# A graph attention kernel: a bound on two of five gathers, a first stage by chunks, and loads issued ahead

## The chip, the cores and the metric

The kernel runs on one core of a Trainium2 chip. The metric is device time in microseconds (us) of one execution, lower is better. Engines are named as in the profile: PE (TensorE matmul), PEld (its weight load), DVE (VectorE), ACT (ScalarE), POOL (GpSimd), SP (SyncE, which issues most DMAs). A reader sees `SPq` or `POOLq` where the engine's queue issues something.

## The reference, cut to what matters

N = 6250 nodes of D = 256, E = 206250 edges sorted by destination, 8 heads of C = 32, edge attributes of 64. Everything is float32.

```python
xn = layernorm(x)
q = (xn @ Wq.T + bq).reshape(N, 8, 32)          # k, v with Wk, Wv in the same way
e = (edge_attr @ We.T).reshape(-1, 8, 32)
k_e, v_e = k[src] + e, v[src] + e
alpha = sum(q[dst] * k_e, -1) / sqrt(32)        # softmax over the edges of a destination
out = segment_sum(v_e * softmax(alpha), dst)
h = gate(out, xn @ Wskip.T + bskip)             # then layernorm, GELU feed-forward, layernorm
x = x + that
x = x + shared_mlp(layernorm(x)) + top2_of_4_experts(layernorm(x))
```

## The kernel before, in words

All of it is one function, `build()`, in three stages, each a block in which every engine runs a program of its own and the engines wait for each other on semaphores. Line numbers are those of the kernel before.

**First stage.** The 6272 padded rows are 49 blocks of 128, taken as seven chunks of seven. SP loads the first destination of each row of 128 edges (`firsts`, L198), the seven chunks of x (L200), then the weights (L201 to L207), then copies the source list in device memory (L208, L209), then loads the second half of the bias `bkv` (L211). DVE looks at all 49 blocks (`bn_stats`, L321) with a count of edge rows between chunks (`count_rows`, L314), forms mean and variance of all blocks at once (L37 to L43), waits for `rstd` from ACT (L383 to L385, Ln and Exp), normalizes chunk by chunk (L340), counts the gathered rows of destinations (L357), and from then on empties k and v out of PSUM with the bias added (`rows_out`, L349). PE transposes (L423), makes q (L445) and k, v (L431; three PSUM buffers). Rows of k and v, 512 floats together, are stored to `kv_rows` in device memory (L234). POOL gathers seven sets of destination rows (`drow`, L257) and builds constants (L267, L274, L293). The offsets at which the edges of each group of nodes start come out of the two counts: they pass through device memory (L225, L227) into `offs`.

**Second stage.** Eight nodes make an oct; two octs, 16 nodes, make a pair with 320 edge slots each; eight pairs make a block of 128 nodes, and there are 49 blocks, 392 pairs. Each pair's edges are gathered from `kv_rows` by their source index: five indirect DMAs of 128 rows x 2 KB, issued by POOL (`gather`, L602). Tiles 0 and 1 belong to the first oct, tiles 3 and 4 to the second, and tile 2 has 64 rows of each, for which DVE joins two halves of index columns (`join_indices`, L650 and L651) into `srcg`. An oct's slots beyond its own edges hold edges of the next octs; they are gathered all the same, and a mask in the scores (L659, L862) removes them. SP loads indices (L534, L535; eight pairs ahead) and edge attributes (L542, L544); POOL gathers six pairs ahead into eight slots `F`. PE transposes k (L849), forms scores (L859, L862), and sums v by weight (L876). The order of the work is written out by hand, and the loop repeats it block by block.

**Third stage.** Skip projection, gate, layer norms, feed-forward and experts, by 13 parts of up to four blocks. SP issues ten small loads (`ws_landed`, L1167), two of normalized rows, then the other weights; DVE waits for all ten before its first sum (L1215), PE as well, before L1464.

The pieces that set the order in the code:

```python
for j in range(GA):                              # POOL, second stage
    pool.wait_ge(idx_ready, 2 * (j + 1))
    gather(j)
...
dve.wait_ge(rstd_done, 2)                        # DVE, first stage
normalize(0)
...
dve.wait_ge(rows_gathered, 16 * BC)
...
dve.wait_ge(bias_landed, 32)
for i in range(N7):
    rows_out(i)
```

Of the kernel before, what the change touches and what calls it, by code (L numbers as in the profile page):

```python
# [22 lines left out]
I32 = mybir.dt.int32  # L23
# [5 lines left out]
P = 128  # L29
# [16 lines left out]
def build(nc, a, out):  # L46
# [42 lines left out]
    BC = -(-(NO + 1) // P)  # L89
    xn_d = nc.dram_tensor("xn_rows", [NP, D], F32, kind="Internal").ap()  # L90
# [27 lines left out]
    with top:  # L118
# [13 lines left out]

        mid = ExitStack()
        with mid:
# [5 lines left out]
            WeP = sbt(mid, "WeP", [P, HR, 2 * C])  # L140
            sel_ready = sem("sel_ready")

            with ExitStack() as s1:
# [7 lines left out]
                lnv = sbt(s1, "lnv", [P, NB])  # L151
                rstd = sbt(s1, "rstd", [P, NB])
                epsc = sbt(s1, "epsc", [P, 1])
# [15 lines left out]
                srow = sbt(s1, "srow", [1, BC * P], I32)  # L169
                srowf = sbt(s1, "srowf", [1, BC * P])  # L170
# [12 lines left out]
                stats_done, rstd_done, xn_ready = sem("stats_done"), sem("rstd_done"), sem("xn_ready")  # L183
# [10 lines left out]

                with nc.Block() as block:
                    @block.sync
                    def _(sp):
                        sp.dma_start(firsts[:, :], a["dst_first"].partition_broadcast(P)).then_inc(first_landed, 16)  # L198
                        for i in range(N7):
                            sp.dma_start(U[:, i * W7:(i + 1) * W7, 0:D], x_d[:, i * W7:(i + 1) * W7, :]).then_inc(x_landed[i], 16)  # L200
                        sp.dma_start(bk_d.rearrange("(d o) -> d o", o=1), a["W3"][:, DE:DE + 1]).then_inc(bk_stored, 16)  # L201
# [4 lines left out]
                        sp.dma_start(Wkv[:, :, D:KV], wv).then_inc(wv_landed, 16)  # L206
                        sp.dma_start(bkv[:, D:KV], a["bv"].partition_broadcast(P)).then_inc(bias_landed, 16)  # L207
                        sp.dma_start(src_d[HP:], a["src"]).then_inc(src_stored, 16)  # L208
                        sp.dma_start(src_d[0:HP], a["src"][0:HP]).then_inc(src_stored, 16)  # L209
# [14 lines left out]
                        sp.wait_ge(start_ready, 1)  # L224
                        sp.dma_start(bound_d.rearrange("(c p) -> p c", p=P), starti[:, :]).then_inc(bounds_stored, 16)  # L225
                        sp.wait_ge(bounds_stored, 16)
                        sp.dma_start(srow[:, :], bound_d.rearrange("(a n) -> a n", a=1)).then_inc(bounds_landed, 16)  # L227
                        for i in range(N7):
                            sp.wait_ge(q_emptied, (i + 1) * Q7)
                            sp.dma_start(q_v[:, :, i * W7 * P:(i + 1) * W7 * P], qs[i % 2][:, :, :]).then_inc(q_stored[i % 2], 16)  # L230
                            if i == 0:
                                sp.dma_start(q_v[:, :, NP:NP + P], qs[0][:, :, 0:P]).then_inc(q_stored[0], 16)
                            sp.wait_ge(kv_emptied, (i + 1) * W7)
                            sp.dma_start(kv_v[:, i * W7:(i + 1) * W7, :], kvs[i % 2][:, :, :]).then_inc(kv_stored[i % 2], 16)  # L234
                            if i + 2 < N7:
                                store_xn(i + 2)
                        for i in range(2):
                            n = len(range(i, N7, 2))
                            if n:
                                sp.wait_ge(xn_stored[i], 16 * n)  # L240
                                sp.wait_ge(q_stored[i], 16 * (n + (i == 0)))
                                sp.wait_ge(kv_stored[i], 16 * n)
                        sp.wait_ge(wep_landed, 16 * KD)
                        sp.wait_ge(src_stored, 32)

                    @block.gpsimd
                    def _(pool):
# [7 lines left out]
                        pool.wait_ge(rowi_ready, 1)  # L255
                        for c in range(BC):
                            pool.indirect_dma_start(  # L257
                                out=drow[:, c, :], out_offset=None, in_=dst_rows,
                                in_offset=bass.IndirectOffsetOnAxis(ap=rowi[:, c:c + 1], axis=0),
                            ).then_inc(rows_gathered, 16)  # L260
# [10 lines left out]
                        for c in range(KD):  # L271
                            for o in range(2):
                                for n in range(ON):
# [3 lines left out]
                                        pattern=[[-ON, HR]], channel_multiplier=1))  # L277
                        chp.step(pool.memset(hmask[:, :], 1.0))
# [7 lines left out]
                                           allow_small_or_imprecise_dtypes=True))  # L286
                        for i in range(2):
                            chp.step(pool.memset(G3[i][:, :, :, :], 0.0))
                            for o in range(2):
                                for h in range(HR):  # L290
                                    for c in range(KD):
# [3 lines left out]
                                                                    channel_multiplier=1))  # L295
                        pool.sem_inc(sel_ready, 1)

                        pool.wait_ge(rows_gathered, 16 * BC)
                        for i in range(N7):
                            pool.wait_ge(xn_ready, (i + 1) * W7)  # L300
                            pool.memset(U[:, i * W7:(i + 1) * W7, :], 0.0).then_inc(U_cleared, 1)
# [3 lines left out]
                    def _(dve):  # L305
                        ch = Chain(dve, "dve1")
                        ch.step(dve.memset(epsc[:, :], LN_EPS))
# [3 lines left out]
                        dve.wait_ge(first_landed, 16)  # L311
# [5 lines left out]
                        c0 = 0  # L317
                        for i in range(N7):
# [3 lines left out]
                            if c0 < BC:  # L322
                                count_rows(c0)
                                c0 += 1
                        for c in range(c0, BC):
                            count_rows(c)
                        ch.step(dve.tensor_scalar(cnt[:, :], cnt[:, :], -1.0, 0.0, ALU.add, ALU.max))
                        ch.step(dve.tensor_copy(rowi[:, :], cnt[:, :]))
                        dve.sem_inc(rowi_ready, 1)
                        dve.wait_ge(tiles_seen, NB)  # L330
                        mean_and_var(dve, ch, stats, mean, var, D)
                        dve.sem_inc(stats_done, 1)

                        def normalize(i):
                            if i >= 2:
# [15 lines left out]
                        dve.wait_ge(rstd_done, 2)  # L351
                        normalize(0)
                        if N7 > 1:
                            normalize(1)
                        dve.wait_ge(rows_gathered, 16 * BC)
                        for c in range(BC):
                            ch.step(dve.tensor_scalar(hits2[:, :], drow[:, c, :], bval[:, c:c + 1], 0.0, ALU.is_lt, ALU.add,  # L357
                                                      accum_out=cnt2[:, c:c + 1]))
                        ch.step(dve.scalar_tensor_tensor(out=cnt[:, :], in0=cnt[:, :], scalar=float(P), in1=cnt2[:, :],
                                                         op0=ALU.mult, op1=ALU.add))  # L360
                        dve.tensor_copy(starti[:, :], cnt[:, :]).then_inc(start_ready, 1)
                        dve.wait_ge(bias_landed, 32)
                        for i in range(N7):
                            rows_out(i)
                            if i + 2 < N7:
                                normalize(i + 2)
                            if i == 0:
                                dve.wait_ge(bounds_landed, 16)
                                ch.step(dve.tensor_copy(srowf[:, :], srow[:, :]))
                                ch.step(dve.tensor_sub(lens[:, :], srowf[:, 1:NO + 1], srowf[:, 0:NO]))  # L370
                                ch.step(dve.tensor_reduce(mlen[:, :], lens[:, :], AX.X, ALU.max))
                                ch.step(dve.tensor_scalar(passes[:, :], mlen[:, :], 1.0, None, ALU.max))
                                ch.step(dve.tensor_scalar(offs[:, 0:NO], srowf[:, 0:NO], float(E), None, ALU.min))

                    @block.scalar
                    def _(act):
# [5 lines left out]
                        act.wait_ge(stats_done, 1)  # L382
                        act.activation(lnv[:, :], var[:, :], ACT.Ln, bias=epsc[:, 0:1]).then_inc(rstd_done, 1)  # L383
                        act.wait_ge(rstd_done, 1)
                        act.activation(rstd[:, :], lnv[:, :], ACT.Exp, scale=-0.5).then_inc(rstd_done, 1)  # L385
# [68 lines left out]
            with ExitStack() as s2:  # L454
                F = [sbt(s2, f"F{i}", [P, T, FP]) for i in range(GB)]
                F3 = [sbt(s2, f"F3{i}", [P, CH]) for i in range(SLOTS)]
                srci = [sbt(s2, f"srci{i}", [P, 2 * KB], I32) for i in range(GB)]
                srcg = [sbt(s2, f"srcg{i}", [P, 1], I32) for i in range(GB)]
# [40 lines left out]
                idx_landed = [sem(f"idx_landed{i}") for i in range(GB)]  # L499
                f3_landed = [sem(f"f3_landed{i}") for i in range(SLOTS)]  # L500
# [1115 lines left out]
```

## Time and profile before

| what | value |
|---|---|
| median of 3 runs | 3575.0 us (3574.94 to 3579.41) |
| profiled execution, its own time | 3579.6 us |
| its span | 3577.9 us |
| busy share of the span | PE 93%, PEld 55%, DVE 53%, ACT 49%, POOL 56% |
| mean granted clock of PE | 0.982 |
| gathers (`L602`) in all | 1592 + 398, 1990 |
| bytes by the queue of POOL's DMAs | 522.25 MB in 159424 packets |
| bytes by the other DMA queue | 148.51 MB in 486464 packets |

The span is cut by stages at 184.5 us (last k and v rows emptied), 226, 2715 and 2770 us. Times in a timeline count from the span's start. A busy time is that of the named engine alone; engines overlap, so busy times don't add up to the span. In a row of lines, `x1567 | 1514.4, 966` says 1567 instructions, 1514.4 us together, 966 ns each; what follows the second bar is the time that the engine stood idle just before them, with what ended it.

### The profile page before, as it was taken

Reading aid. Unit: us, or ns where it says so; the run is one execution under the profiler, and the core shown is the slowest. Engines: PE = TensorE matmul, PEld = TensorE weight load, DVE = VectorE, ACT = ScalarE, POOL = GpSimd, SP = SyncE. Lnnn points to the kernel's source line nnn. Section 1 sums busy time; section 2 is a strip of 40 time slices with the busy share of each in tenths; the row PEclk is TensorE's granted clock in tenths of the full one; section 3 lists DMA queues with packets and bytes.
Section 4 is the critical chain, followed back from the end, with each engine's and each line's share of the span. In section 5 each row is a group of like instructions: output and inputs, shape, how many; then the busy total and the mean of one; then the engine's idle time right before and its main releaser. Section 6 shows DMA issues by size and latency. Waiting matters only on the chain. (4 is left out here: it accounts for less than half of the span.)

```text
span 3577.9 us, 74106 instructions
## 1 busy us (share of the span) xinstructions
PE 3328.7 (93%) x21766; PEld 1953.5 (55%) x21766; DVE 1894.8 (53%) x5189; ACT 1758.9 (49%) x5019; POOL 1992.5 (56%) x2143
## 2 busy tenths in 40 slices
PE   5969999999999999999999999999995899999998
PEld 2435555555555555555555555555553556565565
DVE  6334444444444444444444444444444677777764
ACT  2236555555555555555555555555552232332322
POOL 3067777777777777777777777777772000000000
PEclk9979999999999999999999999999996999999998
DMA  6578888888888888888888888888886000000000
GB/s 184 193 212 244 241 244 242 242 243 244 243 240 240 244 241 243 242 239 245 242 243 242 243 243 243 243 241 241 244 235 180 18 29 19 29 24 24 21 18 18
DMA packets 645948, 671.50 MB, mean 188 GB/s; under 512 B 409748, under 2 KB 509822, under 8 KB 645872
## 3 DMA queue, kind: packets, MB, share of 16 engines
q0 software_dynamic: 159424, 522.25, 46.2%
q1 hardware_dynamic: 486464, 148.51, 19.3%
q8 instruction: 30, 0.49, 0.1%
q14 instruction: 30, 0.25, 0.0%
HBM read 638.25 MB, written 33.05 MB: 188 GB/s over the span
## 5 line engine op out<-in xcount | busy, mean ns | idle before, releaser
L602 POOL DMA_INDIRECT F<-kv_rows,srci x1592 | 1538.1, 966 | 530.2 <-issue 457.7
L876 PE MATMUL pZ<-F,PT 128*64 128x320 f32 x4704 | 757.8, 441 | 0.0
L849 PE MATMUL ring<-ident,F 128*128 128x128 f32 x3954 | 662.2, 282 | 100.3 <-DMA F<-kv_rows,srci 98.0
L849 PEld LDWEIGHTS ring<-ident,F 128*128 128x128 f32 x3954 | 440.3, 141 | 344.8 <-issue 243.5
L770 ACT ACTIVATE FT<-ring 128x512 f32<-128x512 f32 (+1 forms) x1186 | 578.5, 524 | 75.6 <-PE ring L849 67.3
L797 ACT ACTIVATE Zs<-pZ 32x128 f32<-32x128 f32 x1568 | 421.1, 269 | 362.4 <-PE pZ L876 333.7
L671 DVE COPY PT<-pPT 128x384 f32<-128x384 f32 x393 | 219.1, 557 | 681.1 <-PE pPT L869 659.7
L776 ACT ACTIVATE Pw<-pS,nMn 128x384 f32<-128x384 f32 x394 | 229.0, 581 | 589.8 <-DVE nMn L666 575.5
L876 PEld LDWEIGHTS pZ<-F,PT 128*64 128x64 f32 x4704 | 348.4, 136 | 231.2 <-issue 41.7
L1198 POOL TENSOR_TENSOR rs<-vr,half 128x4 f32<-128x4 f32 (+2 forms) x39 | 37.9, 973 | 768.5 <-DVEq L1234 768.5
L602 POOL DMA_INDIRECT F<-kv_rows,srcg x398 | 376.5, 946 | 121.3 <-issue 121.0
L665 DVE TENSOR_REDUCE nmx<-pS 128x1 f32<-128x384 f32 x394 | 219.7, 558 | 323.2 <-PE pS L862 318.8
L859 PE MATMUL pS<-FT,qh 128*32 128x320 f32 x3152 | 294.9, 446 | 9.0 <-issue 9.0
L862 PE MATMUL pS<-F,G 80*64 80x320 f32 x1576 | 300.2, 459 | 0.0
L882 PEld LDWEIGHTS pM<-ident,F 64*128 64x128 f32 x1965 | 150.9, 138 | 193.1 <-issue 193.1
L659 DVE TENSOR_SCALAR F<-F,nid 16x640 f32<-16x640 int32 x395 | 224.0, 567 | 23.5 <-DMA F<-in_edge_attrT 5.8
L869 PE MATMUL pPT<-ident,Pw 128*128 128x128 f32 x1179 | 214.7, 291 | 0.0
L882 PE MATMUL pM<-ident,F 64*128 64x64 f32 x1965 | 204.7, 232 | 0.0
L862 PEld LDWEIGHTS pS<-F,G 80*64 80x64 f32 x1576 | 78.1, 135 | 205.3 <-issue 205.3
L1473 PE MATMUL hid<-rT,W1T 128*128 128x512 f32 (+2 forms) x416 | 181.9, 591 | 7.8 <-ACT h L1418 7.2
L1480 PE MATMUL nat<-W2T,h 128*128 128x256 f32 x784 | 171.6, 379 | 0.7 <-ACT h L1418 0.7
L782 ACT ACTIVATE F<-pM 128x320 f32<-128x320 f32 x393 | 169.6, 431 | 0.0
(204 smaller groups left out, 3875.4 us busy)
## 6 DMA issues: line engine op xcount, KB each, us to landing
F<-in_edge_attrT SPq DMA_DIRECT2D x792, 80.0 KB
F<-kv_rows,srci POOLq DMA_INDIRECT x1592
F<-in_dst SPq DMA_DIRECT2D x792, 20.0 KB
srci<-src_front SPq DMA_DIRECT2D x800, 1.5 KB
kv_rows<-kvs SPq DMA_DIRECT2D x7, 1792.0 KB, 6.4
qb<-q_cols SPq DMA_DIRECT2D x100, 64.0 KB
F<-kv_rows,srcg POOLq DMA_INDIRECT x398
U<-in_x SPq DMA_DIRECT2D x7, 896.0 KB, 10.9
```

Source lines behind the costliest of these rows:

```text
L602: pool.indirect_dma_start(out=F[s][:, t, 0:KV], out_offset=None, in_=kv_d, in_offset=bass.IndirectOffsetOnAxis(ap=idx, axis=0),).then_inc( ...
L659: dve.tensor_scalar(F3[j][DE:K3, :], F3[j][DE:K3, :].bitcast(I32), nid[DE:K3, c], None, ALU.not_equal).then_inc(neq_done, 1)
L665: ch.step(dve.tensor_reduce(nmx[:, j:j + 1], pS[:, 0:SW], AX.X, ALU.max, negate=True))
L671: dve.tensor_copy(PT[:, :, :], pPT[:, 0:SW].rearrange("p (t r) -> p t r", r=P)).then_inc(pt_emptied, 1)
L770: act.activation(FT[j % 2][:, :, t0 * P:t1 * P], ring[n % 2][:, 0:KD * w].rearrange("p (k e) -> p k e", e=w), ACT.Copy).then_inc(ring_empt ...
L776: act.activation(Pw[j % 2][:, :], pS[:, 0:SW], ACT.Exp, bias=nMn[:, j:j + 1], accum_out=lsum[:, j:j + 1]).then_inc(p_done, 1)
L797: act.activation(Zs[r:r + C, 0:P], pZ[r:r + C, c * P:(c + 1) * P], ACT.Copy).then_inc(z_out, 1)
L849: m = pe.transpose(ring[n % 2][:, k * w + (t - t0) * P:k * w + (t - t0 + 1) * P], F[j][:, t, k * P:(k + 1) * P], ident[:, :])
L859: pe.matmul(pS[r:r + C, o * HP:o * HP + OW], qh[half][:, c, g + o, :], FT[j % 2][:, c, o * OW:(o + 1) * OW], start=True, stop=False)
L862: m = pe.matmul(pS[o * HP:(o + 1) * HP, o * HP:o * HP + OW], G3[half][0:K3, g + o, :, :].rearrange("p c r -> p (c r)"), F3[s][0:K3, o * OW ...
L876: m = pe.matmul(pZ[rows, 0:ZW], PT[:, t, rows], F[s][:, o * TO + t, D:FP], start=(t == 0), stop=(t == KB - 1))
L882: m = pe.transpose(pM[:, t * DE:(t + 1) * DE], F3[s][0:DE, t * P:(t + 1) * P], ident[0:DE, 0:DE])
```

## The change

Four parts.

**1. Two bounded gathers.** Tiles 2 and 4 of each pair get an upper bound: an index above it transfers no row, and the destination keeps what it has. DVE's joins write the indices of both tiles, three instructions for a pair in place of two: an index of a slot behind its oct's end becomes a large number. POOL builds the slots' positions `posb`, and DVE the octs' lengths `lenb`, scaled, in the first stage; both tiles of all eight slots `F` are set to zero once. POOL's program has one register move more ahead of each bounded gather.

```diff
+            CUT_TILES = (KB - 1, T - 1)
...
+            def join_indices(dve, j, first, value):
...
+                for rows, n, col, o in ((slice(0, HP), 0, KB - 1, 0), (slice(HP, P), 0, KB, 1), (slice(0, P), 1, 2 * KB - 1, 1)):
+                    dve.scalar_tensor_tensor(out=srcg[j][rows, n:n + 1], in0=posb[rows, col:col + 1], scalar=lenb[rows, first(o)],
+                                             in1=srci[j][rows, col:col + 1], op0=ALU.subtract, op1=ALU.max).then_inc(idx_ready, 1)
...
-                            dve.tensor_copy(srcg[j][0:HP, :], srci[j][0:HP, KB - 1:KB]).then_inc(idx_ready, 1)
-                            dve.tensor_copy(srcg[j][HP:P, :], srci[j][HP:P, KB:KB + 1]).then_inc(idx_ready, 1)
...
+                                if t in CUT_TILES:
+                                    n = CUT_TILES.index(t)
+                                    pool.indirect_dma_start(
+                                        out=F[s][:, t, 0:KV], out_offset=None, in_=kv_d,
+                                        in_offset=bass.IndirectOffsetOnAxis(ap=srcg[s][:, n:n + 1], axis=0),
+                                        bounds_check=NP - 1, oob_is_err=False,
+                                    ).then_inc(gathered[s], 16)
...
+                                dve.memset(F[s][:, KB - 1:T:T - KB, 0:KV], 0.0).then_inc(rows_blank, 1)
```

POOL's order of the gathers of one pair in the loop. Before:

```order
L620 ISA
L602 DMA F<-kv_rows,srci 128x512 x2
L602 DMA F<-kv_rows,srcg 128x512
L602 DMA F<-kv_rows,srci 128x512 x2
L617 REGISTER_ALU
```

With the change (L710 is a bounded gather, L717 one as before):

```order
L736 ISA
L717 DMA F<-kv_rows,srci 128x512 x2
L710 DMA F<-kv_rows,srcg 128x512
L717 DMA F<-kv_rows,srci 128x512
L710 DMA F<-kv_rows,srcg 128x512
L733 REGISTER_ALU
```

The five tiles stand in the same order; the third and the fifth are bounded and take their indices from `srcg`.

**2. The first stage by chunks.** Mean, variance, `rstd` and the normalizing now follow each chunk's look, and `rstd` is a power taken on POOL (L346 of the change) in place of ACT's Ln and Exp. The counts of edge rows lie between the emptied tiles of chunks 0 and 1, POOL's `drow` gathers between its two builds of `G3`, the counts of these in chunk 3, and the bounds' way through device memory behind chunk 3. The copy of the source list stands behind the first two stores of normalized rows. The last store of k and v is two, of five blocks and of two.

SP's first DMAs before (`U<-in_x` is a chunk of x, `in_WvT` the weights of v):

```order
L198 DMA firsts<-in_dst_first 128x1617
L200 DMA U<-in_x 128x7x256 x7
L201 DMA bk_row<-in_W 256x1
L202 DMA Wk<-in_Wk 128x2x256
L203 DMA WqT<-in_WqT 128x2x256
L204 DMA bq<-in_bq 128x2
L206 DMA Wkv<-in_WvT 128x2x256
L207 DMA bkv<-in_bv 128x256
L208 DMA src_front<-in_src 16x12936
L209 DMA src_front<-in_src 16x4
L211 DMA bkv<-bk_row 128x256
```

With the change:

```order
L269 DMA U<-in_x 128x7x256
L272 DMA bk_row<-in_W 256x1
L273 DMA Wk<-in_Wk 128x2x256
L274 DMA WqT<-in_WqT 128x2x256
L275 DMA bq<-in_bq 128x2
L277 DMA Wkv<-in_WvT 128x2x256
L269 DMA U<-in_x 128x7x256
L280 DMA bkv<-in_bv 128x256
L281 DMA firsts<-in_dst_first 128x1617
L269 DMA U<-in_x 128x7x256 x5
L285 DMA bkv<-bk_row 128x256
```

The first chunk of x and the weights stand first; the copies of the source list are no longer ahead of the bias.

DVE in the first stage, with the change, from the third chunk's look to the first emptied tiles (L436 is `bn_stats`, L455 empties a tile, L424 counts edge rows); before, `BN_STATS` of all seven chunks stands ahead of the first such tile:

```order
L436 BN_STATS stats<-U 128x6 x7
L37 TENSOR_TENSOR mean<-stats 128x7
L38 TENSOR_TENSOR var<-mean 128x7
L39 SCALAR_TENSOR_TENSOR var<-var,stats 128x7
L40 TENSOR_TENSOR var<-var,stats 128x7
L41 TENSOR_SCALAR var<-var 128x7
L42 TENSOR_TENSOR mean<-stats 128x7
L43 TENSOR_SCALAR mean<-mean 128x7
L430 TENSOR_SCALAR var<-var 128x7
L455 TENSOR_TENSOR kvs<-pkv,bkv 128x512 x2
L424 TENSOR_SCALAR hits,cnt<-firsts,bval 128x1617
L455 TENSOR_TENSOR kvs<-pkv,bkv 128x512 x2
```

Two chunks are looked at and normalized ahead of these rows; the third is looked at just before the first tile is emptied.

**3. First indices.** The index loads of the first eight pairs are issued by SP behind chunk 4's stores of the first stage, and the joins of the first seven pairs by DVE ahead of the last chunk's tiles. The second stage opens with the clearing of two slots, a semaphore, and the gathers; SP opens it with q, the edge weights and edges.

```diff
+                            if i == I_INDEX:
+                                sp.wait_ge(src_stored, 32)
+                                sp.wait_ge(offs_ready, 1)
+                                at = starts(0, 2 * AHEAD)
+                                for j in range(AHEAD):
+                                    load_indices(sp, at[2 * j], at[2 * j + 1], j)
...
+                            if i == N7 - 1:
+                                dve.wait_ge(sel_ready, 1)
+                                for j in range(AHEAD - 1):
+                                    join_indices(dve, j, lambda o: slice(2 * j + o, 2 * j + o + 1), IDX)
                             rows_out(i)
```

**4. The last stage's first loads.** SP issues six of the ten loads and the first normalized rows at the end of the second stage's program (`load_first`), into tiles of their own. The four of the layer norms' scales and biases have a semaphore of their own, for which DVE waits where they are first used (L1290 before).

```diff
+                        load_first(sp)
...
-                    dve.wait_ge(ws_landed, 16 * NW3S)
+                    dve.wait_ge(ws_landed, 16 * (NW3S - 4))
...
+                        if p == 0:
+                            dve.wait_ge(ln_landed, 64)
```

## Rows read from the trace of the kernel before

**Rows 1.** Windows: from:to, length, busy us of each engine, granted clock, DMA share.

```profile
0.00:184.50 184.50, 141.70 (x410) 69.10 (x410) 87.57 (x193) 41.78 (x85) 39.52 (x111) 1.00 0.55 183
...
226.00:2715.00 2489.00, 2384.70 (x18426) 1386.52 (x18418) 1195.30 (x3476) 1458.60 (x4459) 1890.36 (x1965) 1.00 0.86 242
...
2770.00:3577.90 807.90, 769.78 (x2796) 474.75 (x2796) 573.21 (x1424) 247.32 (x448) 37.05 (x38) 0.98 0.07 22
```

**Rows 2.** Waits of POOL in the loop (total us, times, longest).

```profile
POOL F L602 <- issue: 569.6, 1869, 0.3
```

**Rows 3.** Lines of POOL in the loop: busy us, mean ns of one, idle before.

```profile
L602 POOL DMA_INDIRECT F<-kv_rows,srci x1567 | 1514.4, 966 | 477.5 <-issue 450.4 <-DVE srcg L651 21.6 <-PE pZ L876 5.2
L602 POOL DMA_INDIRECT F<-kv_rows,srcg x392 | 370.8, 946 | 119.5 <-issue 119.1 <-DVE srcg L651 0.3
```

**Rows 4.** PE: its longest wait in the loop, then timeline, one block early on.

```profile
PE ring L849 <- DMA F<-kv_rows,srci: 93.5, 148, 4.3
...
235.27 0.60 PE L849 MATMUL ring<-ident,F 128*128 128x128 f32 x4
...
282.83 0.60 PE L849 MATMUL ring<-ident,F 128*128 128x128 f32 x4
```

**Rows 5.** POOL before the loop: lines, then timeline of the first short-row gather.

```profile
L257 POOL DMA_INDIRECT drow<-in_dst,rowi x7 | 7.0, 998 | 38.6 <-DVEq L329 36.8 <-issue 1.8
L274 POOL TENSOR_SCALAR_AFFINE_SELECT selh<-selh 128x4 f32<-128x4 f32 x32 | 6.1, 190 | 5.0 <-POOL selh L274 0.5
...
38.53 1.16 POOL L257 DMA_INDIRECT drow<-in_dst,rowi  x1 [36.81 <-DVEq L329]
```

**Rows 6.** Timeline of POOL and DVE in one pair: start, duration.

```profile
1000.79 0.76 DVE L677 TENSOR_TENSOR qh<-qb,hmask 128x256 f32<-128x256 f32 x2
1001.19 1.19 POOL L602 DMA_INDIRECT F<-kv_rows,srci  x1 [0.30 <-issue]
...
1005.19 0.94 POOL L602 DMA_INDIRECT F<-kv_rows,srci  x1 [0.30 <-issue]
...
1005.73 0.16 DVE L666 TENSOR_TENSOR nMn<-nmx,nMo 128x1 f32<-128x1 f32 x1
```

**Rows 7.** Timeline of the first stage.

```profile
8.23 2.38 DVE L321 BATCH_NORM_STATS2 stats<-U 128x6 f32<-128x256 f32 x7 [6.77 <-DMA U<-in_x]
10.54 1.88 DVE L314 TENSOR_SCALAR_CACHE_REDUCE hits<-firsts,bval 128x1617 f32<-128x1617 int32 x1
...
21.81 0.59 SPq L209 DMA_DIRECT2D src_front<-in_src  x1
...
38.32 0.24 DVE L37 TENSOR_TENSOR mean<-stats 128x49 f32<-128x49 f32 x1
...
56.15 0.69 DVE L349 TENSOR_TENSOR kvs<-pkv,bkv 128x512 f32<-128x512 f32 x1 [1.36 <-PE pkv L431]
...
67.71 4.57 PE L445 MATMUL pq<-xT,WqT 128*128 128x512 f32 x11
```

**Rows 8.** DMA issues: count, KB each, median us from issue to landing.

```profile
xnb<-xn_rows SPq DMA_DIRECT2D x11, 512.0 KB, 3.9
...
bkv<-in_bv SPq DMA_DIRECT2D x1, 128.0 KB, 10.6
bkv<-bk_row SPq DMA_DIRECT2D x1, 128.0 KB, 5.8
```

**Rows 9.** Timeline from the first stage into the second.

```profile
191.41 0.31 DVE L633 MEMSET pS<- 64x64 f32 x2 [6.89 <-PEq L195]
191.89 0.48 DVE L634 MEMSET pZv<- 128x512 f32 x1 [0.18 <-issue]
...
196.04 0.97 POOL L602 DMA_INDIRECT F<-kv_rows,srci  x1 [45.39 <-DVE srcg L651]
```

**Rows 10.** Timeline, start of the third stage.

```profile
2726.10 1.76 DVE L1211 MEMSET e<- 1x2048 f32 x1 [2.72 <-PEq L526]
...
2738.86 0.42 DVE L1215 TENSOR_TENSOR w<-wbt 128x256 f32<-128x256 f32 x1 [11.00 <-DMA lnp<-in_ln_b]
```

More of the change, by code:

```diff
@@ L131, in build, with load_first @@
         consts_ready = sem("consts_ready")
+        W = 4
+        cuts = [0, 3] if NB > 5 else [0]
+        while NB - cuts[-1] > 0:
+            cuts.append(min(cuts[-1] + W, NB))
+        parts = list(zip(cuts[:-1], cuts[1:]))
+        NS = len(parts)
+        wd = [t1 - t0 for t0, t1 in parts]
+        assert max(wd) <= W
+        xn0 = sbt(top, "xnb0", [P, W, D])
+        WskT = sbt(top, "WskT", [P, KD, D])
+        rows = sbt(top, "rows", [P, 3 * D + NE])
+        wbt = sbt(top, "wbt", [P, 3, D])
+        ws_landed = sem("ws_landed")
+        xn_landed = [sem(f"xn_landed3{i}") for i in range(2)]
+        def load_first(sp):
+            first = [
+                (WskT[:, :, :], a["WskipT"].rearrange("(k p) c -> p k c", p=P)),
+                (rows[:, 0:D], a["bskip"].partition_broadcast(P)),
+                (rows[:, D:2 * D], a["b2"].partition_broadcast(P)),
+                (rows[:, 2 * D:3 * D], a["sb3"].partition_broadcast(P)),
+                (rows[:, 3 * D:3 * D + NE], a["gb"].partition_broadcast(P)),
+                (wbt[:, :, :], a["Wbeta"].rearrange("(k d) -> k d", k=3).partition_broadcast(P)),
+            ]
+            assert len(first) == NW3S - 4
+            for dst, src in first:
+                sp.dma_start(dst, src).then_inc(ws_landed, 16)
+            t0, t1 = parts[0]
+            sp.dma_start(xn0[:, 0:t1 - t0, :], xn_v[:, t0:t1, :]).then_inc(xn_landed[0], 16)
         mid = ExitStack()
@@ L193, in build @@
                 WKT = 2
+                I_COUNT, I_BOUNDS, I_INDEX = 1, 3, 4
+                assert N7 >= 6 and W7 == 7
                 with nc.Block() as block:
@@ L253, in _, with root, clear @@
                         pool.memset(WeP[:, :, :], 0.0).then_inc(wep_cleared, 1)
[L255 to L260, printed above, removed]
+                        pool.memset(half1[:, :], -0.5).then_inc(half_ready, 1)
+                        pool.wait_ge(half_ready, 1)
+                        def root(i):
+                            m = slice(i * W7, (i + 1) * W7)
+                            pool.wait_ge(stats_done, i + 1)
+                            pool.tensor_tensor(rstd[:, m], var[:, m], half1[:, :], ALU.pow).then_inc(rstd_done, 1)
+                        def clear(i):
+                            pool.wait_ge(xn_ready, (i + 1) * W7)
+                            pool.memset(U[:, i * W7:(i + 1) * W7, :], 0.0).then_inc(U_cleared, 1)
+                        root(0)
+                        root(1)
                         chp = Chain(pool, "pool1")
@@ L315, in count_rows, with moments, look @@
                                                       accum_out=cnt[:, c:c + 1]))
-                        c0 = 0
-                        for i in range(N7):
+                        def moments(i):
+                            m = slice(i * W7, (i + 1) * W7)
+                            mean_and_var(dve, ch, stats[:, m, :], mean[:, m], var[:, m], D)
+                            ch.step(dve.tensor_scalar(var[:, m], var[:, m], LN_EPS, None, ALU.add))
+                            dve.sem_inc(stats_done, 1)
+                        def look(i):
                             dve.wait_ge(x_landed[i], 16)
@@ L321, in _ @@
                                 dve.bn_stats(stats[:, m, :], U[:, m, 0:D]).then_inc(tiles_seen, 1)
[L322 to L332, printed above, removed]
+                            dve.wait_ge(tiles_seen, (i + 1) * W7)
                         def normalize(i):
+                            dve.wait_ge(rstd_done, i + 1)
                             if i >= 2:
@@ L548, in load_q @@
                             sp.dma_start(qb[half][:, :, :], q_v[:, :, bass.ds(first, HP)]).then_inc(qb_landed[half], 16)
-                        def starts(first, n):
-                            _, at = nc.values_load_multi_w_load_instructions(
-                                offs[0:1, bass.ds(first, n)], engines=[mybir.EngineType.SP], min_val=0, max_val=E,
-                                skip_runtime_bounds_check_because="clamped to E by the vector engine")
-                            return at
-                        at = starts(0, 2 * AHEAD)
-                        for j in range(AHEAD):
-                            load_indices(at[2 * j], at[2 * j + 1], j)
                         for i in range(2):
```

234 lines of the change are left out of this document (137 added, 97 removed).

## The prediction

> **What bounds the kernel now.** I read the windows first [rows 1]: three stretches hold nearly all of the time, 184.5 us, 2489 us and 807.9 us, and in each PE is busy most of it, 141.7, 2384.7 and 769.8 us. So the first stage has 43 us in which PE stands, the third 38, and the middle, though PE is busy for 96% of it, must be asked what PE would wait for. The waits of POOL in the loop [rows 2] say that 1869 of its 1959 gathers follow their predecessor after 0.3 us and wait for nothing but issue: POOL never rests there. The lines [rows 3] give its pace: busy and idle of both kinds of gather are 1514.4 + 477.5 + 370.8 + 119.5 = 2482.2 us for 392 pairs, **6.335 us a pair**. PE waits for gathers 148 times, 93.5 us in all [rows 4]. The two timeline rows of the same group show PE's own pace, in a block early on in which data was at hand: the same transposes come again after 282.83 - 235.27 = 47.56 us, eight pairs, **5.945 us a pair**. The middle is therefore paced by POOL's issue of gathers, and 0.39 us a pair, 155 us over 398 pairs of gathers (1990 / 5), is what a faster POOL could bring before PE is the bound. That POOL is busy only 1890 us of 2489 is no slack: the 0.3 us between gathers is part of each.
>
> **The change, term by term.** All terms stand against the profiled execution, 3579.6 us; its span is 1.7 us less, and the median of the runs shown, 3575.0, is 4.6 us less.
>
> *Bounded gathers.* From the input, the tail slots of tile 2 are 53.6 of 128 on average and those of tile 4 are 55.8, mean 54.7, 43% of a bounded gather. No row of the trace shows a gather that leaves rows out. Bounds of what one such gather costs on POOL, against 0.946 us [rows 3]: below, all of it in proportion to rows, 0.946 x 0.43 = 0.40 us less; above, 0.21 more, the dearest gather shown, 1.16 us [rows 5], if the comparison with a bound makes the instruction heavier. In between: the seven gathers of 512-byte rows take 0.998 us each [rows 5], as much as those of 2 KB, so the time goes with something other than bytes, with rows or with the instruction. If 0.19 us (POOL's short operation in the same group) is fixed and the rest goes by rows kept, 0.756 x 0.427 = 0.32 us are saved. Nothing tells rows from instruction; I take half of this, 0.16 us, 0.32 a pair. POOL's pace becomes 6.01 us, still above PE's 5.945, so that the whole counts: 0.32 x 398 = **-127 us**. The extra register move ahead of each bounded gather costs nothing: between pairs two register moves and two semaphore waits already stand, and the gap there is 0.3 us as well. If it were not hidden by that gap, 0.05 us each would be 40 us. Bytes fall by 17%; DMA share is 0.86 [rows 1], no queue ends last, so this is worth nothing by itself.
>
> A page of the Trainium skill speaks against this term: "DMA: Bandwidth & Descriptors", section "Anatomy of one DMA — SWDGE (gpsimd) path", says of descriptor generation that "You can emit a lot of descriptors before the incremental cost shows up". By it the term would be 0; the trace has no row with fewer rows to weigh it by. That is rival B below, which stands on rows alone.
>
> *Joins.* Three DVE instructions a pair for two, all with two inputs in SBUF. In the trace a 128x1 instruction of this kind, 0.16 us, lies inside a gather that takes 0.94 us [rows 6], no longer than others; a gather behind the larger ones (two, 0.76 us) takes 1.19. The nearest row by size is the first, so 0; the dearest reading is 0.25 us for 0.76 us of such work, 3 x 0.16 x 0.33 x 392 = +62 us. DVE itself is busy for 1195 of 2489 us.
>
> The Trainium skill, "SBUF — State Buffer", section "Who interferes with whom", says that a DVE instruction with two SBUF inputs contends with a GpSimd instruction that reads SBUF, and that the other fully blocks. By it each join could hold a gather for its whole 0.16 us, +188 us over 392 pairs; the 0.94 us row disagrees, the 1.19 us row agrees.
>
> *First stage, its start.* Before, k and v of the first chunk are first emptied at 56.15 [rows 7], behind looks at all seven chunks, one reckoning of all moments, the round over ACT, and the counts. Now DVE waits there for the bias only, then for one chunk's look and moments. The bias's last load is issued behind the same loads less the two source copies; the last of these ended at 22.40 [rows 7], and without their 1.1 us that is 21.3. It then lands after 5.8 us, as it did, at 27; or not before the other loads have, which the other half of the bias did 10.6 us after its issue [rows 8] at 20.66, at 31.3. I take 29.3. A look is 2.38 us, eight small moments of at most 0.24 us and their gaps 2.3 [rows 7]: the first tile is emptied at 34.0. Seven tiles took 11.56 us, to 67.71, where PE starts chunk 1, 1.93 apart; three are by then ready in the three buffers, so two gaps shrink to the 0.69 us of one: 9.1 us, chunk 1 starts at 43, **-24 us** (-20 to -28). From there PE paces the stage, (184.5 - 67.71) / 6 = 19.5 us a chunk, if DVE keeps up: chunk 1's tiles now share DVE with four counts (1.88 each), a look with moments, and a normalizing, about as long as a look: 7 x 0.69 + 7.5 + 4.7 + 2.4 = 19.4 us [rows 7]. That cover is thin, and is why the end of the range is -20. POOL's work is moved too, but its 39.5 busy us [rows 1] lie beside 184.5.
>
> *First stage, its end.* DVE stands 6.89 us between its last tile and the next stage [rows 9], in which the store of seven blocks lands. Now the last store is of two blocks, 512 KB; such a transfer lands after 3.9 us [rows 8], with half a microsecond for its start: **-2.5** (0 to -3). *First gather.* It starts 4.63 us after the stage opens (191.41 to 196.04), behind index loads and joins [rows 9]. Now a memset of twice 0.48 us and a gap stand there, 1.25 us: **-3.4**. What would be late next is SP's q and edge weights; both are issued ahead of where they were, behind no index loads.
>
> *Third stage.* DVE's first sum waits 11.0 us for the last of ten loads [rows 10]; six are now issued in the loop's tail, four needed only some 20 us later, by which they have landed (issue plus 6.8 us at most). DVE starts behind its memset of 1.76 us, at 2727.9 on the old scale instead of 2738.86: **-11**. PE's first weights behind that are issued 4 us earlier and not needed until 20 us after the last issue; if they are late instead, 4 to 7 of the 11 are left.
>
> Sum: -127 + 0 - 24 - 2.5 - 3.4 - 11 = -168, 3411.7 for such an execution, **3407** for the median.
>
> **The rivals.** *A, the forecast:* bounded gathers are shorter in proportion to rows, 0 to 0.40 us each. For it: POOL's time does not follow bytes. At the end of 0.40 PE's pace takes over, -155 instead of -127: 3379. With 0.03 us each, -24: 3510.
>
> *B, the bounded gathers take as long as they did.* For it: 512-byte rows and 2 KB rows take the same [rows 3, 5], and every gather, wherever it stands, takes 0.94 to 0.95 unless something collides, which looks like a cost of the instruction. Then the other terms alone count: 3575 - 41 = **3534**. PE waits for gathers as now.
>
> *C, slower: a bounded gather costs POOL more.* The mechanism is a comparison of each index with the bound, done by POOL inside its gather, at the place that paces the middle. The other terms give 41 us; 796 bounded gathers eat these up from 0.051 us each. At 0.21, the upper bound, +167: **3701**. For it: nothing excludes it, and POOL's gathers differ by 0.02 us only among each other, so that no row shows what an option costs. Against it: 128 rows of 512 bytes or of 2 KB cost the same, so that little of the 0.95 us seems to lie in work on a row.
>
> *D, slower: the joins block POOL* for their whole length, three times 0.16 us a pair, +188 and so 3595. For it the 1.19 us gather, against it the 0.94 us one [rows 6].
>
> **How the numbers follow.** A 0.55, B 0.25, C 0.16, D 0.04. A measurement of this kernel can tell some 0.2% (7 us) from no change. A and B lie wholly on the faster side, 0.80. C and D hold 0.20; of it 0.03 falls within 0.2%, where 0.042 to 0.060 us each cancel the 41, and 0.16 beyond; a sliver of C, 0.01, is still faster. So faster 0.81, same 0.03, slower 0.16. The range takes A with its ends and B with 12 us for the first stage's and the third's uncertain terms: 3375 to 3546. A's own range is 3375 to 3510.
>
> **What would show it.** In the profile after: the two lines of POOL apart, plain gathers at about 0.96 us and bounded ones at 0.79 (A), 0.95 (B) or above 1.0 (C); POOL's queue carries 17% less than 522 MB in any case, and if it doesn't, the bound does nothing. POOL's pace per pair near 6.0, with PE's waits for gathers smaller and POOL's waits for PE beginning. The first tile emptied at 34 us, the stage's end near 160, the first gather about 1.3 us behind the stage's opening, DVE's first sum of the third stage right behind its memset. Plain gathers that grow would speak for D. The prediction is wrong if bounded gathers are not shorter, whatever else holds.

## The result and the profile after

The changed kernel takes **3595.0 us** (median of 8 runs, 3592.9 to 3597.9) against 3575.4 us before (8 runs): ratio 1.0055, 95% interval 1.0044 to 1.0066. It is slower by 20 us, where 3407 was forecast.

The lines of POOL in the loop, after (columns as in [rows 3]; L717 is a plain gather, L710 a bounded one; these windows begin and end a little elsewhere than those of before, so paces are worked out from counts):

```profile
L717 POOL DMA_INDIRECT F<-kv_rows,srci x1140 | 1101.0, 966 | 347.5 <-issue 337.8 <-DVE srcg L205 9.2 <-PE pZ L994 0.6
L710 POOL DMA_INDIRECT F<-kv_rows,srcg x759 | 770.1, 1015 | 231.3 <-issue 210.9 <-DVE srcg L205 19.5 <-PE pZ L994 0.9
```

Plain gathers take 0.966 us as before; bounded ones take **1.015**, where the gather from joined indices took 0.946 [rows 3]. The gaps are still 0.30 us. Five gathers now take (1101.0 + 347.5 + 770.1 + 231.3) / 1899 x 5 = **6.450 us a pair**, 0.115 more than 6.335. The timeline of POOL shows it without any average, kind beside kind:

```profile
1000.90 0.95 POOL L717 DMA_INDIRECT F<-kv_rows,srci  x1 [0.30 <-DVE srcg L205]
1002.15 1.01 POOL L710 DMA_INDIRECT F<-kv_rows,srcg  x1 [0.30 <-issue]
1003.46 0.95 POOL L717 DMA_INDIRECT F<-kv_rows,srci  x1 [0.30 <-issue]
```

The queue of POOL's DMAs (packets, MB, share) tells that the bound does what it says, and what it doesn't:

```profile
q0 software_dynamic: 159424, 431.34, 41.1%
```

Bytes fall from 522.25 MB by 17%, as worked out; the packets are 159424, not one fewer than before. PE's largest wait in the loop, after (total us, times, longest), to set beside the first of [rows 4]:

```profile
PE ring L967 <- DMA F<-kv_rows,srcg: 119.9, 189, 1.9
```

In all PE now waits 119.9 us for gathers, 26 more: POOL still paces the middle, and more slowly.

The first stage, after: first its timeline, then the waits of DVE, then PE's starts of chunks 2 to 6.

```profile
35.68 1.29 DVE L455 TENSOR_TENSOR kvs<-pkv,bkv 128x512 f32<-128x512 f32 x2
47.33 3.17 PE L576 MATMUL pq<-xT,WqT 128*128 128x512 f32 x7
```

```profile
DVE srowf L472 <- DMA brow<-bounds: 10.3, 1, 10.3
```

```profile
66.91 6.18 PE L576 MATMUL pq<-xT,WqT 128*128 128x512 f32 x16
86.48 6.18 PE L576 MATMUL pq<-xT,WqT 128*128 128x512 f32 x16
106.06 6.18 PE L576 MATMUL pq<-xT,WqT 128*128 128x512 f32 x16
134.88 6.18 PE L576 MATMUL pq<-xT,WqT 128*128 128x512 f32 x16
154.46 6.18 PE L576 MATMUL pq<-xT,WqT 128*128 128x512 f32 x16
```

The first tile is emptied at 35.7 us (56.15 before) and chunk 1 begins at 47.3 (67.71 before) [rows 7], 20.4 us earlier. Then every chunk follows after 19.6 us, but for one: from 106.06 to 134.88 it is 28.8. There DVE stands 10.3 us for the starts of the nodes' edges on their way through device memory, and PE, with three full buffers, stands behind it. 9.2 of the 20.4 us are lost again.

From the first stage into the second, and the opening of the third (timeline):

```profile
177.24 0.91 DVE L751 MEMSET F<- 128x1024 f32 x1 [3.86 <-PEq L265]
178.44 1.08 POOL L717 DMA_INDIRECT F<-kv_rows,srci  x1 [37.41 <-DVE F L751]
```

```profile
2744.27 0.43 DVE L814 TENSOR_TENSOR U<-Utmp,pM 128x264 f32<-128x264 f32 x1
...
2755.28 1.76 DVE L1309 MEMSET e<- 1x2048 f32 x1 [10.58 <-PEq L652]
2757.08 0.42 DVE L1313 TENSOR_TENSOR w<-wbt 128x256 f32<-128x256 f32 x1
```

The stage opens 3.86 us after DVE's last tile instead of 6.89, and the first gather 1.20 us behind that instead of 4.63 [rows 9]. In the third stage DVE's first sum comes right behind its memset, as forecast; but the memset comes 10.6 us after DVE's last work, where it was 2.7 [rows 10]. POOL gives a second measure: its first work of the third stage, and in brackets the time since its last gather, before and after:

```profile
2725.61 0.11 POOL L1185 MEMSET tri<- 128x16 f32 x1 [8.83 <-POOLq L526]
```

```profile
2754.79 0.11 POOL L1283 MEMSET tri<- 128x16 f32 x1 [9.08 <-POOLq L652]
```

Counted from the last gather, the stage opens nearly as it did. What moved is the last gather against DVE: it began 7.1 us ahead of DVE's last instruction of the loop before (2715.84 and 2722.95), and 0.4 us behind it after (2744.71 and 2744.27).

So the 17.8 us between the two spans split thus: first gather -17.6 (196.04 to 178.44); from there to DVE's last work of the loop +38.9; from that to the first sum of the third stage -3.1 (15.5 to 12.4); the rest -0.4.

The 38.9 us are fewer than the gathers lost: from the first gather to the last it is 2519.8 us before and 2566.3 after, 46.5 more. The difference of 7.6 lies near the loop's end. Before, PE stood there for a gather, the longest wait of [rows 4], and in the 5 us from 2690 the granted clock was 0.53, near the lower of its two levels (1.2 and 2.4 GHz). The timeline, then the window:

```profile
2687.30 0.65 PE L849 MATMUL ring<-ident,F 128*128 128x128 f32 x4 [4.30 <-DMA F<-kv_rows,srci]
2690.37 1.12 PE L849 MATMUL ring<-ident,F 128*128 128x128 f32 x4
```

```profile
2690.00:2695.00 5.00, 5.00 (x21) 3.35 (x21) 3.54 (x11) 2.02 (x5) 3.78 (x5) 0.53 0.96 296
```

An estimate of its price: the next pair begins 9.61 us after this one (2696.91), where 6.38 stand between two such pairs early on (253.51 to 259.89); with the 4.30 of the wait that is 7.5 us. After, no wait for a gather from 2640 us on is longer than 0.8, and the clock is 1.00 up to 2730. Why the gather came late there before is open.

### The profile page after: what moved, and what is told of

Its sections match the earlier page's. It is cut to its first block and busy times, and to the rows that moved or that the text cites. A ratio compares the mean times of both kernels' runs of the same rounds, so it can differ in the third digit from the quotient of the medians.

```text
span 3595.7 us, 76583 instructions
## 1 busy us (share of the span) xinstructions
PE 3346.4 (93%) x21766; PEld 1958.2 (54%) x21766; DVE 2047.1 (57%) x5650; ACT 1758.5 (49%) x5015; POOL 2048.1 (57%) x2154
## 3 DMA queue, kind: packets, MB, share of 16 engines
q0 software_dynamic: 159424, 431.34, 41.1%
## 5 line engine op out<-in xcount | busy, mean ns | idle before, releaser
L717 POOL DMA_INDIRECT F<-kv_rows,srci x1194 | 1152.9, 966 | 401.1 <-issue 353.0
L710 POOL DMA_INDIRECT F<-kv_rows,srcg x796 | 808.0, 1015 | 242.6 <-issue 221.9
L994 PEld LDWEIGHTS pZ<-F,PT 128*64 128x64 f32 x4704 | 347.9, 136 | 231.3 <-issue 42.2
L205 DVE SCALAR_TENSOR_TENSOR srcg<-posb,lenb,srci 64x1 int32<-64x1 f32 (+1 forms) x1197 | 259.8, 217 | 81.3 <-issue 25.4
```

Source lines behind the costliest of these rows:

```text
L205: dve.scalar_tensor_tensor(out=srcg[j][rows, n:n + 1], in0=posb[rows, col:col + 1], scalar=lenb[rows, first(o)], in1=srci[j][rows, col:col ...
L710: pool.indirect_dma_start(out=F[s][:, t, 0:KV], out_offset=None, in_=kv_d, in_offset=bass.IndirectOffsetOnAxis(ap=srcg[s][:, n:n + 1], axi ...
L717: pool.indirect_dma_start(out=F[s][:, t, 0:KV], out_offset=None, in_=kv_d, in_offset=bass.IndirectOffsetOnAxis(ap=srci[s][:, col:col + 1], ...
L994: m = pe.matmul(pZ[rows, 0:ZW], PT[:, t, rows], F[s][:, o * TO + t, D:FP], start=(t == 0), stop=(t == KB - 1))
```

## Experiments

All kernels are the changed kernel with the edit shown, timed in turn with the kernel before; ratios are to that. The theory: a bound costs POOL some 0.06 us in every gather that has it, whatever it leaves out. Rivals: the joins are what holds POOL up; or rows left out do save time and the check costs more than they save.

**1. No bound, joins kept.** The joins' positions are moved so far below zero that only real indices come out.

```diff
-chp.step(pool.tensor_scalar(posb[:, :], posb[:, :], 0.5, SKIP, ALU.add, ALU.mult))
+chp.step(pool.tensor_scalar(posb[:, :], posb[:, :], -1000.0, SKIP, ALU.add, ALU.mult))
...
-                                        bounds_check=NP - 1, oob_is_err=False,
```

> The changed kernel with its two bounded gathers made plain again, and its joins, still three a pair, writing only real indices, so that every row is gathered. All else of the change stays. Theory (a bound costs POOL about 0.06 us in each of 796 gathers, whatever it leaves out): the middle goes back to about 6.33 us a pair and the time to 3595 - 46 = 3549 us. Rival 1 (the joins hold POOL up, not the bound): the joins are still there, so about 3595. Rival 2 (left-out rows do save something and the check eats more): also near 3549, told apart by the runs with real and with unreal indices.

Measured: 3547.5 us, ratio 0.9922 (0.9906 to 0.9939). POOL's lines in the loop:

```profile
L716 POOL DMA_INDIRECT F<-kv_rows,srci x1157 | 1120.0, 968 | 352.7 <-issue 341.4 <-DVE srcg L205 9.4 <-PE pZ L993 1.8
L710 POOL DMA_INDIRECT F<-kv_rows,srcg x772 | 732.5, 949 | 235.5 <-issue 210.2 <-DVE srcg L205 25.3
```

Gathers from joined indices are back at 0.949 us and the pace at 6.326 us a pair, with all three joins still there. The joins hold nothing up; rival D of the prediction falls. It had named 3595 us, the time that was measured, but only by adding its 188 us to a saving that didn't come: that the number fits is chance. This run also holds every term of the forecast but the bound's, and is 27 us below the kernel before, where these terms were to give 41.

**2. Bound, real indices only.** The first part of the edit above alone; the bound stays.

> The changed kernel with the bound kept on two gathers, but the joins write real indices only, so that no row is left out. Theory: the cost is the check's alone and rows left out give nothing back, so bounded gathers stay at 1.01 us and the time at 3595 us; POOL's queue carries 522 MB again. Rival 2: left-out rows, 43% of a bounded gather, save r us each time; then the gathers are longer by r here, and with r = 0.05 the time is 3635 us.

Measured: 3600.6 us, 1.0075 (1.0059 to 1.0092).

```profile
L710 POOL DMA_INDIRECT F<-kv_rows,srcg x756 | 762.0, 1008 | 230.4 <-issue 204.1 <-DVE srcg L205 26.2
```

No row is left out, POOL's queue carries 522.25 MB again, and a bounded gather takes 1.008 us. Against run 1, which differs in the bound alone, this is 53 us for 796 gathers, 0.067 each.

**3. Bound, every index above it.** With `+1000.0` in place of `-1000.0`; tiles 2 and 4 transfer nothing, and the attention sums lack these edges.

> The changed kernel with every index of tiles 2 and 4 above the bound, so that these gathers transfer no row at all; the attention sums lack these edges. Theory: 1.01 us a bounded gather and 3595 us as with 43% left out, while POOL's queue carries 40% less than 522 MB, 313. Rival 2: the saving of r for 43% becomes 2.3 r; with r = 0.05 the time is 3595 - 53 = 3542 us.

Measured: 3591.2 us, 1.0048 (1.0031 to 1.0065).

```profile
L710 POOL DMA_INDIRECT F<-kv_rows,srcg x757 | 773.7, 1022 | 230.6 <-issue 228.8 <-DVE srcg L205 1.8
```

```profile
q0 software_dynamic: 159424, 313.99, 31.8%
```

A gather that moves nothing takes 1.022 us, and the queue still counts 159424 packets. From no row left out through 43% to all, the times are 3600.6, 3595.0 and 3591.2 us, the bounded gather 1.008, 1.015 and 1.022 us. An undisturbed one (the median) takes 1.007 us in all three, and from the first gather to the last it is 2566.6, 2566.3 and 2564.7 us. So left-out rows shorten no gather. The few us between the times are small (the intervals of neighbours overlap), and a part of them lies near the loop's end: in run 2 PE stands 4.47 us for a gather there, as in the kernel before, while in the changed kernel and in run 3 no such wait in the loop is longer than 1.9.

**4. Bound on all five, real indices.** Run 2, with the same two arguments on the plain gather.

> The changed kernel with a bound on all five gathers of a pair, all indices real. Theory: 1194 more gathers at 0.06 us, +72: 3667 us, and POOL's pace 6.63 us a pair. If the cost came from the joined index tile, or from alternating between bounded and plain gathers, it would not grow in this proportion.

Measured: 3643.3 us, 1.0192 (1.0175 to 1.0209); pace 6.562 us a pair.

```profile
L717 POOL DMA_INDIRECT F<-kv_rows,srci x1116 | 1128.1, 1011 | 340.4 <-issue 330.6 <-DVE srcg L205 9.2 <-PE pZ L995 0.6
L710 POOL DMA_INDIRECT F<-kv_rows,srcg x744 | 745.8, 1002 | 226.9 <-issue 212.0 <-DVE srcg L205 15.0
```

The plain gathers go from 0.971 to 1.011 us as soon as they are bounded, so the cost belongs to the bound. The size was missed: 43 us more for 1194 gathers, 0.036 each and not 0.06. Undisturbed ones take 1.00 here where bounded ones between plain ones take 1.01; why the mixture costs that hundredth stays open.

**5. The bound's value in a register, written once.**

```diff
+                        last_row = nc.alloc_register(mybir.EngineType.Pool, "last_row")
+                        pool.reg_mov(last_row, NP - 1)
...
-                                        bounds_check=NP - 1, oob_is_err=False,
+                                        bounds_check=last_row, oob_is_err=False,
```

> The changed kernel (3595 us) with the bound's value moved into a register of POOL once, ahead of the loop, instead of once before each bounded gather. Theory: the 0.06 us lie in the gather itself, which checks its indices, so 3595 us and bounded gathers at 1.01 us. Rival: the register move is the cost, in the time counted as the gather's; then 0.95 us and 3547 us.

Measured: 3591.6 us, 1.0048 (1.0031 to 1.0065); bounded gathers 1.015 us, as with a move before each. The register move is not the cost. That the time goes into comparing the indices is the reading left over; no run varies the rows of a bounded gather to show it.

**6. Half the rows, named.** Run 1, with tile 4's gather over 64 partitions instead of 128; the other rows are left out of the sums.

```diff
+                                    r = P if n == 0 else P // 2
...
-                                        out=F[s][:, t, 0:KV], out_offset=None, in_=kv_d,
-                                        in_offset=bass.IndirectOffsetOnAxis(ap=srcg[s][:, n:n + 1], axis=0),
+                                        out=F[s][0:r, t, 0:KV], out_offset=None, in_=kv_d,
+                                        in_offset=bass.IndirectOffsetOnAxis(ap=srcg[s][0:r, n:n + 1], axis=0),
```

> As the run without a bound (3547 us), but tile 4's gather takes 64 rows instead of 128: the second half of its rows is left out of the instruction itself, and of the sums. It measures what a row costs POOL. Theory (the cost is the instruction's): 0.95 us as with 128 rows, and 3547 us. Rival (a share goes with the rows that an instruction names, the 0.756 us that the forecast took): 0.95 - 0.38 = 0.57 us, 0.38 us a pair, which ends just at PE's own pace, 3547 - 150 = 3397 us.

Measured: 3544.3 us, 0.9909 (0.9892 to 0.9925), 3 us below run 1. The first row below is tile 2's gather, of 128 rows; the second tile 4's, of 64:

```profile
1001.69 0.95 POOL L717 DMA_INDIRECT F<-kv_rows,srci  x1 [0.30 <-issue]
1002.95 0.90 POOL L711 DMA_INDIRECT F<-kv_rows,srcg  x1 [0.30 <-DVE srcg L205]
```

**7. Sixteen rows.** The same with `P // 8`.

> As the one before with 16 rows in tile 4's gather instead of 64: a second point on the same line. Theory: 0.95 us, 3547 us. Rival: 0.28 us if a share of 0.756 goes with rows; the gain ends at PE's own pace, 5.945 us a pair, so some 3395 us, and POOL's waits turn from issue to PE.

Measured: 3513.5 us, 0.9824 (0.9807 to 0.9840), 34 us below run 1.

```profile
1002.66 0.95 POOL L711 DMA_INDIRECT F<-kv_rows,srcg  x1 [0.30 <-issue]
1003.92 0.95 POOL L717 DMA_INDIRECT F<-kv_rows,srci  x1 [0.30 <-issue]
1005.17 0.86 POOL L711 DMA_INDIRECT F<-kv_rows,srcg  x1 [0.30 <-issue]
```

128, 64 and 16 rows take 0.95, 0.90 and 0.86 us: 0.09 us for 112 rows, **0.8 ns a row and some 0.85 us for the instruction**. Both the theory (nothing goes with rows) and the rival (0.756 us do) missed; the first by little. The sixteen rows give 6.246 us a pair, 0.08 less than run 1, and 0.08 x 398 = 32 of the 34 us. The half rows should have given 0.05 x 398 = 20 and gave 3: its pace is 6.303, only 0.023 less, since the plain gathers were longer there, 974 ns against 968. Why they were is open. That is 9 us, and 3.6 of them go at the third stage's opening, 13.2 us after DVE's last work where run 1 has 9.6.

By the Trainium skill, "DMA: Bandwidth & Descriptors", section "Anatomy of one DMA — SWDGE (gpsimd) path", many descriptors go out before the incremental cost shows. The 0.95, 0.90 and 0.86 us agree in the main: eight times the rows cost a tenth more, though that tenth shows from the first step on, 0.04 us from 16 rows to 64.

**8. The wait for the edges' starts a chunk later.** Run 1 and

```diff
-                                if i == I_BOUNDS + 1:
+                                if i == I_BOUNDS + 2:
```

> As the run without a bound (3547 us), and DVE's wait for the starts of the nodes' edges moved from the third tile of chunk 4 of the first stage to that of chunk 5. Theory: in the changed kernel DVE stands there for 10.3 us, PE's chunk 5 begins 28.8 us after chunk 4 instead of 19.6, and that is what the first stage lost against the forecast; a chunk later the starts have landed, so 3547 - 9 = 3538 us. Rival: PE is slowed by DVE's work between the tiles and not by the wait; then 3547.

Measured: 3539.1 us, 0.9897 (0.9880 to 0.9913), 8.4 us below run 1; PE's chunks then start at 45.05, 64.62, 84.20, 103.77, 123.35 and 142.93 us, without a gap, and the first gather comes at 166.93 instead of 176.03.

**9. The last stage's first loads where that stage begins.** Run 1, with `load_first` called there.

```diff
-                        load_first(sp)
...
+                    load_first(sp)
                     load_xn(1)
```

> As the run without a bound (3547 us), but the last stage's first seven loads are issued where that stage begins, as before the change; the separate wait for the layer norms' four stays. Theory: DVE's first sum waits again for six of the ten loads, some 7 to 11 us, so 3554 to 3558 us. Rival: the gain at the stage's opening is given back later by the feed-forward's weights; then 3547.

Measured: 3548.0 us, 0.9924 (0.9908 to 0.9941), the same as run 1. First run 1, then this one (timeline of DVE, from its last work of the loop):

```profile
2698.65 0.43 DVE L813 TENSOR_TENSOR U<-Utmp,pM 128x264 f32<-128x264 f32 x1
...
2708.68 1.76 DVE L1308 MEMSET e<- 1x2048 f32 x1 [9.61 <-PEq L652]
2710.48 0.43 DVE L1312 TENSOR_TENSOR w<-wbt 128x256 f32<-128x256 f32 x1
```

```profile
2696.65 0.43 DVE L812 TENSOR_TENSOR U<-Utmp,pM 128x264 f32<-128x264 f32 x1
...
2700.14 1.76 DVE L1308 MEMSET e<- 1x2048 f32 x1 [3.06 <-PEq L652]
2708.49 0.43 DVE L1312 TENSOR_TENSOR w<-wbt 128x256 f32<-128x256 f32 x1 [6.58 <-DMA wbt<-in_Wbeta]
```

From DVE's last work to its first sum it is 11.4 us in both: with the loads issued early the stage opens 6.5 us later, without them DVE waits 6.6 us inside it. The rival was right that the gain is given back, though not by the feed-forward's weights: the opening itself is later. POOL's first work of the stage comes 13.98 us after its last gather in run 1, and 8.69 in this one.

**10. These loads ahead of the loop.** The version of run 8, with the call moved from behind the second stage's loop to ahead of it.

```diff
+                        load_first(sp)
                         longest, loop = long_loop(sp)
...
-                        load_first(sp)
```

> The version without a bound and with the late wait (3539 us), with the last stage's seven early loads issued ahead of the second stage's loop instead of behind it. Theory: issued behind the loop they are under way when the second stage ends, and the stage's end waits for them: without a bound the last stage opens 9.6 us after DVE's last work with them, 3.1 us without, which is all that they save (with and without them it is 11.4 us from DVE's last work to its first sum). Ahead of the loop they have long landed: opening 3 us after DVE's last work, the first sum 1.8 us behind it, so 11.4 becomes 4.9 and the time 3532 us. Rival: the opening is late for another reason (the stage's code, say), and it stays at 3539 us.

Measured: **3532.2 us**, 0.9881 (0.9864 to 0.9897), the lowest median of all; the interval overlaps that of run 8.

```profile
2693.48 0.43 DVE L813 TENSOR_TENSOR U<-Utmp,pM 128x264 f32<-128x264 f32 x1
2695.19 1.76 DVE L1308 MEMSET e<- 1x2048 f32 x1 [1.28 <-PEq L652]
2696.98 0.43 DVE L1312 TENSOR_TENSOR w<-wbt 128x256 f32<-128x256 f32 x1
```

```profile
2694.70 0.11 POOL L1282 MEMSET tri<- 128x16 f32 x1 [8.86 <-POOLq L652]
```

Where the loads are long done, the third stage opens 1.3 us after DVE's last work, against 7.6 in run 8, and 8.86 us after POOL's last gather, against 12.52. This bears out that the loads behind the loop delayed the opening there; that the stage's end waits for their landing is a reading that these traces fit. The gain in time is not shown to come from it: DVE's last work itself came 6.4 us later than in run 8 (2693.48 and 2687.06), so that the first sum starts at 2696.98 here and at 2696.88 there, and the two profiled spans differ by 2.4 us, all of it behind that sum.

Where no load is under way (before the change, and in runs 9 and 10) the stage opens 8.7 to 8.9 us after POOL's last gather, whatever DVE did. The changed kernel, with 9.08, is close to that though its loads stand behind the loop, and so are runs 3 and 5, with 8.27 and 7.99. That the stage's end waits for the last gathers (398 pairs of them for 392 pairs) is argued from these traces; no run leaves the six out.

## Why the prediction was wrong

**Bounded gathers, -127 us: the step that failed.** It took 0.756 us of a gather to go with the rows kept, and half of that as saved, since "nothing tells rows from instruction". A row costs 0.8 ns, so even 54.7 rows never named would have saved 0.04 us; and a row left out by a bound saves none of it, as runs 2 and 3 show. On top the bound costs 0.069 us a gather (0.946 to 1.015), 0.115 us a pair, some 46 us by pace; 38.9 us of it arrive at DVE's last work, as the 4.30 us wait near the loop's end and the lower clock behind it, some 7.5 us, are gone. Rival C named this cost inside the gather, its place and the point from which it decides, 0.051 us, and got 0.16. The row in hand, 512-byte gathers as dear as those of 2 KB, could not tell rows from instruction, as both have 128 rows; yet A took it as a reason for rows, and the argument against C took it as a sign that little of the time lies in work on a row. A at 0.55 had no row for it. (The upper bound, 1.16 us as the dearest gather shown, missed the 1.19 of [rows 6]; nothing hangs on it.)

**First stage, -24: a wait was missed.** The first tile at 34 us (measured 35.7) and chunk 1 at 43 (47.3) were near; 1.7 of the 4.3 us are the first tile's, and the other 2.6 lie between chunk 0's tiles, where DVE now also counts. The prediction weighed DVE's load in chunk 1, which held; the change's own new wait in chunk 4, for data that pass through device memory, was not priced: 10.3 us, 9.2 of them on PE. Run 8 shows that it was this wait.

**Stage's end, -2.5, and first gather, -3.4:** -3.0 and -3.4. **Joins, 0:** run 1 shows it, 0.949 us beside three joins.

**Third stage, -11: mostly given back.** The term took DVE's opening as fixed. It is not: the wait of 11.0 us is gone, but the opening comes 7.9 us later against DVE's last work (2.72 to 10.58), which leaves 3.1. In the changed kernel this goes with POOL's last gather, after which the stage opens 9.08 us, 8.83 before; beside the 7.99 of run 5, the shortest of all, the loads can hold 1.1 us of it at most. In runs 1 and 8, without the bound, the loads delay it as well (13.98 and 12.52 us after the last gather).

With the terms as measured, -20.4 + 9.2 - 3.0 - 3.4 + 38.9 - 3.1 - 0.4 = +17.8, the difference of the spans.

## What to carry to other kernels

Before counting on fewer rows or bytes, ask what the engine that issues a gather pays by the row and what by the instruction; vary the rows of one instruction to find out. Loads issued ahead of a stage's end should land well ahead of it: without the bound the next stage opened 12.5 and 14.0 us after POOL's last gather with them behind the loop, and 8.7 and 8.9 without. Compare such a gain from a fixed point of the span, such as the first gather, and not only from the last work ahead of it, which moves too. Data that went through device memory and back needed a chunk (19.6 us) more between store and use here.

## What the runs showed of the hardware that was not expected

A gather of 128 rows costs POOL 0.95 us, of 16 rows 0.86. A bound adds 0.06 us, in the gather and not in the register move, and the queue's packets stay at 159424 when bytes fall to 431 or to 314 MB, while 64 or 16 named rows lower them (146688 and 140320). A bounded gather that moves nothing takes as long as one that moves all its rows, 1.007 us undisturbed.
